# Splitting a row maximum into two bf16 terms by two independent GpSimd operations

**Profiler page.** How to read it: one execution, slowest core, us unless ns; L and a number is a source line. 1 busy time by engine, 2 the same in 40 slices (tenths; PEclk the granted TensorE clock), 3 DMA queues, 4 the chain that set the end, 5 groups by cost and what they waited for, 6 DMA issues and landing times.

```text
span 1019.8 us, 18367 instructions
## 1 busy us (share of the span) xinstructions
PE 656.6 (64%) x5466; PEld 521.1 (51%) x5466; DVE 781.3 (77%) x2356; ACT 592.7 (58%) x868; POOL 562.6 (55%) x969
## 2 busy tenths in 40 slices
PE   2640367887777867958868859788972502956850
PEld 1320045665655645736646647567862501956740
DVE  5798899999799799889979979999647600656561
ACT  3541968678677767766777866876434100534441
POOL 2250465855836747648546655635136077577753
PEclk9785558989987969979879778789995555979895
DMA  8131021121111111111211211112100025444310
GB/s 264 47 63 20 0 42 22 23 42 22 23 36 26 22 21 34 28 21 21 41 22 21 41 22 21 21 22 83 27 1 0 0 106 195 150 133 133 115 36 12
DMA packets 88053, 50.48 MB, mean 49 GB/s; under 512 B 69403, under 2 KB 82078, under 8 KB 87984
## 3 DMA queue, kind: packets, MB, share of 16 engines
q1 hardware_dynamic: 81968, 32.82, 14.3%
q0 software_dynamic: 6016, 16.92, 5.0%
HBM read 21.12 MB, written 12.35 MB: 33 GB/s over the span
## 4 chain that ended last, share of the span: by engine, by line
DVE 40%; PE 22%; issue 15%; POOL 11%; ACT 9%; DVEq 1%; DMA 1%; ACTq 0%; POOLq 0%; SPq 0%
DVE za L1435 12%; PE yps L816 9%; DVE za L1442 7%; DVE zb L1413 5%; PE tra L794 4%; DVE za L1449 3%; POOL out_x L651 3%; ACT za L1153 3%; POOL rows_d L637 3%; PE tra L790 2%; POOL zb L657 2%; PE score L717 1%; PE score L737 1%; POOL var L657 1%; ACT pt L1126 1%
## 5 line engine op out<-in xcount | busy, mean ns | idle before, releaser
L1435 DVE SCALAR_TENSOR_TENSOR za<-za,acb 128x256 f32<-128x256 f32 (+1 forms) x512 | 212.1, 479 | 2.9 <-ACT za L1119 2.9
L816 PE MATMUL yps<-pt,vone 128*72 128x128 f32 x1536 | 199.4, 286 | 0.0
L737 PE MATMUL score<-opd 32*128 32x128 f16 (+1 forms) x1024 | 87.7, 275 | 166.3 <-DVE mxs L1442 97.3
L816 PEld LDWEIGHTS yps<-pt,vone 128*72 128x72 f32 x1536 | 181.6, 151 | 6.6 <-issue 3.8
L1442 DVE CUSTOM_DVE_ANT_0 za<-score,za 128x256 f32<-128x256 f32 (+1 forms) x512 | 150.4, 354 | 21.4 <-DVE za L1435 19.5
L556 POOL CAST mterm<-mxs 128x4 bf16<-128x4 f32 (+1 forms) x96 | 48.2, 502 | 193.5 <-DVE mxs L1442 180.0
L737 PEld LDWEIGHTS score<-opd 32*128 32x128 f16 x1024 | 32.1, 98 | 221.6 <-DVE mxs L1442 110.1
L1413 DVE TENSOR_SCALAR zb<-score 128x1024 f32<-128x1024 f32 x96 | 113.1, 1218 | 29.3 <-issue 25.6
L794 PE MATMUL tra<-ident,za 128*128 128x128 f32 x768 | 134.0, 303 | 0.0
L1153 ACT ACTIVATE za<-zb 128x1024 f32<-128x1024 f32 x96 | 100.4, 1046 | 35.0 <-DVE zb L1413 34.8
L1126 ACT ACTIVATE pt<-tra 128x512 f32<-128x512 f32 x192 | 106.6, 595 | 15.0 <-PE tra L794 12.6
(11 more groups left out here) (213 smaller groups left out, 1205.2 us busy)
## 6 DMA issues: line engine op xcount, KB each, us to landing
rows_d<-za SPq DMA_DIRECT2D x1, 5280.0 KB, 21.3
za<-rows_d SPq DMA_DIRECT2D x10, 528.0 KB, 3.8
za<-in_w,zb POOLq DMA_INDIRECT x40, 3.8
out_x<-zb,za POOLq DMA_INDIRECT x40, 2.3
xin<-in_x SPq DMA_DIRECT2D x1, 512.0 KB, 5.0
opd<-stk SPq DMA_TRANSPOSE x32, 4.3
rows_d<-big,zb POOLq DMA_INDIRECT x32, 2.4
big<-in_wo SPq DMA_DIRECT2D x1, 256.0 KB
```

The source lines that it names most:

```text
L737: last = nc.tensor.matmul(bank2[:, col:col + width], opd[32 * r:32 * r + 32, par, kind, 0, tt, g, :], opd[32 * r:32 * r + 32, par, kind, 1 ...
L816: last = nc.tensor.matmul(yps[0:YW, col:col + P], vflat[:, par, t, first:first + YW], pt[:, k % 4, n * P:(n + 1) * P], start=(k == 0 and n ...
L1435: last = V.scalar_tensor_tensor(v, v, acb[:, par, tt * H + h:tt * H + h + 1], v, ALU.mult, ALU.mult)
```

**Starting point.**

| what | before |
|---|---|
| time, median of 3 | 1026.7 us (1025.67 to 1027.18) |
| profiled execution, its time / its span | 1021.7 us / 1019.8 us |
| VectorE busy | 781.3 us (77%) |
| TensorE busy | 656.6 us (64%) |
| ScalarE busy | 592.7 us (58%) |
| GpSimd busy | 562.6 us (55%) |
| VectorE idle before L1413 | 29.3 us, 25.6 of it issue |
| VectorE idle before L1442 / L1435 / L1449 | 21.4 / 2.9 / 0.6 us |
| L556, L558, L561, L563, L566, each 96 times | median 265, 206, 214, 201, 189 ns |
| GpSimd idle before L556 | 193.5 us, 180.0 of it for the maxima of L1442 |

**Task.**

```python
inner = -einsum(q_hyp[..., :1], k_hyp[..., :1]) + einsum(q_hyp[..., 1:], k_hyp[..., 1:])
dist = arccosh(maximum(-inner, 1.0 + 1e-06))
scores = (1.0 - alpha) * scores_euclid + alpha * (-(dist * dist) / curv_k)
scores = where(causal, scores, -inf)
attn = softmax(scores, axis=-1) * spike_mask
y = einsum('bhts,bhsd->bhtd', attn, v)
```

**Modification.** The first term becomes the upper 16 bits of the f32 maximum, read in place, and the second is the maximum minus these bits, rounded to bf16. Neither needs the other's result. The third term, the two remainders and the four waits between operations go. The selection matrices have two ones a column instead of three, and the transpose and ScalarE's copy handle 8 or 16 rows instead of 12 or 24.

```diff
-                term = [... for i in range(3)]
-                rest = [mrest[:, u, i, 0:nh].rearrange("p (r g) -> p r g", r=2) for i in range(2)]
+                top = mxs[:, par, tt * H:(tt + 1) * H].bitcast(BF16).rearrange("p (g r b) -> p b r g", r=4, b=2)[:, 1]
+                top = top[:, rows[0]:rows[0] + 2, quads[0]:quads[0] + len(quads)]
+                term = [... for i in range(2)]
                 reuse(pool, mt_ps, b * NC_ + c - 1)
                 pool.sem_inc(seen)
-                nc.gpsimd.tensor_copy(term[0], m).then_inc(mt_step, 1)
-                pool.wait_ge(mt_step, k0 + 1)
-                nc.gpsimd.tensor_tensor(rest[0], m, term[0], ALU.subtract).then_inc(mt_step, 1)
-                pool.wait_ge(mt_step, k0 + 2)
-                pool.sem_inc(seen)
-                nc.gpsimd.tensor_copy(term[1], rest[0]).then_inc(mt_step, 1)
-                pool.wait_ge(mt_step, k0 + 3)
-                nc.gpsimd.tensor_tensor(rest[1], rest[0], term[1], ALU.subtract).then_inc(mt_step, 1)
-                pool.wait_ge(mt_step, k0 + 4)
-                pool.sem_inc(seen)
-                nc.gpsimd.tensor_copy(term[2], rest[1]).then_inc(mt_ok, 1)
+                nc.gpsimd.tensor_copy(term[0], top).then_inc(mt_ok, 1)
+                nc.gpsimd.tensor_tensor(term[1], m, top, ALU.subtract).then_inc(mt_ok, 1)
...
-                pe.wait_ge(mt_ok, b * NC_ + c + 1)
+                pe.wait_ge(mt_ok, (b * NC_ + c) * 2 + 2)
                 reuse(pe, mr_ok, b * NC_ + c)
-                nc.tensor.transpose(mxt[0:3 * nh, c % 2, :], mterm[:, c % 2, 0:3 * nh],
+                nc.tensor.transpose(mxt[0:2 * nh, c % 2, :], mterm[:, c % 2, 0:2 * nh],
                                     identb[:, :]).then_inc(mt_ps, 1)
```

More of the change, by code:

```diff
@@ L108, in sandwich @@
         MB = 96
-        mterm = sb("mterm", [P, 2, 3 * 8], BF16)
-        mrest = sb("mrest", [P, 2, 2, 8])
+        mterm = sb("mterm", [P, 2, 2 * 8], BF16)
         mrow = sb("mrow", [P, 2, P], BF16)
@@ L285, in sandwich @@
         mt_ok = sem("mt_ok")
-        mt_step = sem("mt_step")
         mt_ps = sem("mt_ps")
@@ L351, in sandwich @@
         seen = sem("seen")
-        CONSTS = 17
+        CONSTS = 15
         EUC, HYP = 0, 1
@@ L465, in _ @@
             for k, nh in enumerate((4, 8)):
-                on = slice(MB, MB + 3 * nh)
-                at = [ident[on, MB + i * nh:MB + (i + 1) * nh] for i in range(3)]
+                on = slice(MB, MB + 2 * nh)
+                at = [ident[on, MB + i * nh:MB + (i + 1) * nh] for i in range(2)]
                 nc.gpsimd.tensor_tensor(pick[nh][on, :], at[0], at[1], ALU.add).then_inc(const_ok, 1)
-                pool.wait_ge(const_ok, 12 + 3 * k)
-                nc.gpsimd.tensor_tensor(pick[nh][on, :], pick[nh][on, :], at[2], ALU.add).then_inc(const_ok, 1)
-                pool.wait_ge(const_ok, 13 + 3 * k)
+                pool.wait_ge(const_ok, 12 + 2 * k)
                 nc.gpsimd.tensor_scalar(pick[nh][on, :], pick[nh][on, :], -1.0, 0.0, ALU.mult,
@@ L539, in values @@
                 last.then_inc(v_ok, 1)
-            MS = 4
             def split_max(b, par, c):
@@ L547, in split_max @@
                 u = c % 2
-                k0 = (b * NC_ + c) * MS
                 pool.wait_ge(sc_ok, b * NC_ + c + 1)
@@ L551, in split_max @@
                 m = m[:, rows[0]:rows[0] + 2, quads[0]:quads[0] + len(quads)]
-                term = [mterm[:, u, i * nh:(i + 1) * nh].rearrange("p (r g) -> p r g", r=2) for i in range(3)]
-                rest = [mrest[:, u, i, 0:nh].rearrange("p (r g) -> p r g", r=2) for i in range(2)]
+                top = mxs[:, par, tt * H:(tt + 1) * H].bitcast(BF16).rearrange("p (g r b) -> p b r g", r=4, b=2)[:, 1]
+                top = top[:, rows[0]:rows[0] + 2, quads[0]:quads[0] + len(quads)]
+                term = [mterm[:, u, i * nh:(i + 1) * nh].rearrange("p (r g) -> p r g", r=2) for i in range(2)]
                 reuse(pool, mt_ps, b * NC_ + c - 1)
                 pool.sem_inc(seen)
-                nc.gpsimd.tensor_copy(term[0], m).then_inc(mt_step, 1)
-                pool.wait_ge(mt_step, k0 + 1)
-                nc.gpsimd.tensor_tensor(rest[0], m, term[0], ALU.subtract).then_inc(mt_step, 1)
-                pool.wait_ge(mt_step, k0 + 2)
-                pool.sem_inc(seen)
-                nc.gpsimd.tensor_copy(term[1], rest[0]).then_inc(mt_step, 1)
-                pool.wait_ge(mt_step, k0 + 3)
-                nc.gpsimd.tensor_tensor(rest[1], rest[0], term[1], ALU.subtract).then_inc(mt_step, 1)
-                pool.wait_ge(mt_step, k0 + 4)
-                pool.sem_inc(seen)
-                nc.gpsimd.tensor_copy(term[2], rest[1]).then_inc(mt_ok, 1)
+                nc.gpsimd.tensor_copy(term[0], top).then_inc(mt_ok, 1)
+                nc.gpsimd.tensor_tensor(term[1], m, top, ALU.subtract).then_inc(mt_ok, 1)
             def add_roots(s, par, c):
@@ L1128, in evac_max @@
             def evac_max(b, c):
-                rows = slice(MB, MB + 6 * len(CHUNKS[c][2]))
+                rows = slice(MB, MB + 4 * len(CHUNKS[c][2]))
                 act.wait_ge(mt_ps, b * NC_ + c + 1)
                 reuse(act, t_ps, (b * NC_ + c - 1) * 2)
-                nc.scalar.activation(mrow[rows, c % 2, :], mxt[0:6 * len(CHUNKS[c][2]), c % 2, :],
+                nc.scalar.activation(mrow[rows, c % 2, :], mxt[0:4 * len(CHUNKS[c][2]), c % 2, :],
                                      ACT.Copy).then_inc(mr_ok, 1)
```

**Effect.** Change in run time: +3.9%.

The kernel became slower: 1065.03 us median (1063.72 to 1067.23, 4 runs) against 1026.18 us (1022.68 to 1027.18, 4 runs), a ratio of 1.0393 with a 95% interval of 1.0366 to 1.0421. The profiled execution after took 1065.3 us with a span of 1063.4 us.

The account below looks back on a forecast made before the run. The prediction took VectorE to bound the batch loop. Held multiplications +42 us, earlier token work -9 us and the last step about -1 us summed to +32 to +34 us: 1060 us, range 1032 to 1073 us.

Parts of the forecast that it names:

- VectorE bounds the batch loop: Batch loop: VectorE idles only 29.3 us before L1413, 21.4 before L1442, so what lengthens it lengthens the kernel.
- The split of the maxima on GpSimd is slack: GpSimd's split in the batch loop: TensorE does not wait there for its result, mterm.
- L570 would start 1.67 us after the start of VectorE's own addition: GpSimd's addition L570 would start about 497.5 instead of 498.64 in the shown step, inside the L1435 group.
- GpSimd wins: Each L570 would hold VectorE's L1435 for its 2.36 us less about 0.3, +2.05; two per step, 15 steps.
- gets 0.63 back: VectorE's addition L1449 would no longer meet L570, -0.63 us, leaving +1.4 us per L570, +42 us in all.
- The token work: GpSimd's token work starts about 1 us earlier, freeing stretched L1435: about -0.9 in eight steps, -0.3 in others, -9 us.
- the way to the other side: L570 slips past the L1435 group or VectorE keeps its turn: about 1017 us; chance of a faster kernel 0.12.
- The one microsecond given to the unfilled last step: The last, unfilled step of the batch loop saves about 1 us of chain.

**Why the prediction was right, and where a term was off.**

The main cause: in each of the 15 steps in which VectorE multiplies for one batch and clamps for the next, two GpSimd additions of 128x1024 (L570) now start about 1.2 us earlier, inside a group of four VectorE multiplications (L1435, 128x256), and hold it. The multiplications of this shape took 107.4 us before and 170.2 us after. With nothing changed in the old kernel but these additions issued earlier, it took 1062.8 us against 1025.2; the changed kernel, which takes 1065.0, took 1032.3 with them held back to their old place. The prediction had this mechanism and its size. Its smaller terms were off, and that the time of 1060 us came so near is in part luck, as the last points show.

Point by point:

- VectorE bounds the batch loop, so what lengthens it lengthens the kernel. Right in the main, not one for one: in the attention (from the first multiplication to the end of the last, 619.3 us before and 659.9 after) VectorE's busy time rose by 48.0 us and the stretch by 40.6, since 7.4 us of its idle time went. ScalarE's and TensorE's busy time over the whole span moved by 0.9 and 4.6 us.
- The split of the maxima on GpSimd is slack. Right in what matters: five dependent operations became two independent ones and nothing was gained in the loop. With the two additions kept in their old place the shorter split did not make the kernel faster (1032.3 us against 1025.2; about 5 of the 7 us between them are the price of holding the additions back, since each started 0.18 us behind the multiplications).
- L570 would start 1.67 us after the start of VectorE's own addition (L1449, 128x1024) and so inside the multiplications; before, it was 2.81 us. It started 1.63 us after it.
- GpSimd wins and holds the four multiplications for +2.05 us, and L1449, no longer beside L570, gets 0.63 back. Measured +2.10 (3.77 against 1.67) and -0.63 (1.22 against 1.85). Thirty times 1.47 is 44 us, where the prediction had 42. With only one of the two additions of a step held back the kernel took 1045.8 us, between 1032.3 and 1065.0. "Wins" is too strong in general. Beside operations of GpSimd that follow each other without a pause, the two engines took turns, one instruction each. The group of eight multiplications that took 5.42 us in the kernel before shows it: they ran beside three L520 and one L522 (the prediction names L520 alone), of 1.16 to 1.20 us each; the first multiplication took 0.88 us, the next three 1.24 each and the last four 0.34.
- The token work (GpSimd's L491 to L522), which starts about 1 us earlier, gives 9 us back. This term was wrong in sign, and 14 us off. The multiplications of 128x128, which run beside it, took 104.7 us before and 109.4 after. In the steps where VectorE turns its loop they did get shorter, as forecast (5.42 to 4.40 us in one of them), but there are five such steps and the prediction counted eight. In the other steps the prediction took 0.3 us off. But GpSimd's operations now come earlier into the first of the two groups of eight, and the stretched group reaches further into GpSimd's row and meets the next operations too: in one such step the two groups went from 3.31 + 3.24 us to 5.46 + 2.18, +1.1. So the way to the other side that the prediction named, in which the additions do no harm and only the token work and the end count, would not have led to 1017 us either: with the additions kept off the multiplications the kernel took 1032.3 us, or, less the 5 us of the wait, some 1027 (an estimate).
- A term was missing: VectorE's idle time in the attention fell by 7.4 us. Before the clamp it no longer waited for TensorE's products (3.7 us before, none after), and near the end of the attention it waited 3.2 us for them instead of 6.8. This offset about half of the 14 us by which the token term was off. In all the attention became 40.6 us longer and the median 38.9, against a forecast of 32 to 34. Had the idle time stayed, the kernel would have taken some 1072 us (an estimate, 1065.0 + 7.4), at the very end of the range.
- The one microsecond given to the unfilled last step is too small to be seen in this: from VectorE's last statistics of the attention output (764.57 us before, 806.18 after) to the end the two profiled runs took 255.2 and 257.2 us, a difference of 2 us in work that the change does not touch.

The exclusion of the two engines, seen in the profile before at L1449 (1.85 us while L570 ran, 1.22 without), is what the Trainium skill states in SBUF — State Buffer, section "Who interferes with whom": a VectorE instruction with two inputs in SBUF contends with a GpSimd instruction that reads SBUF, since its second input comes through the read interface that the two engines share, and the sharing is an exclusive lock. The trace agrees for the multiplications (+2.10 us beside a GpSimd addition of 2.6) and the additions (1.85 against 1.22). The same section says that a VectorE instruction with at most one SBUF input, outside its two-port modes, does not contend. Here too the trace agrees: L1442 (the addition from PSUM with the row maximum), with one of its two inputs in PSUM, took 93.8 us over its 256 operations of 128x256 in both kernels, though L570 ran beside it before and mostly not after.

**What to carry to other kernels.**

Where VectorE is the bottleneck and shares its tiles' memory with GpSimd, a long GpSimd operation has a right place and a wrong one. Here the addition cost VectorE nothing beside work with one of its inputs in PSUM (93.8 us for L1442 with and without it), and nearly its whole length beside short instructions with two SBUF inputs (2.10 us of 2.36). Before shortening slack work on GpSimd, follow its program to the next long operation and ask what VectorE will be doing at the new start; a chain of small dependent operations can be the delay that keeps it in its place. If the place matters, tie it to it (a wait on VectorE's counter brought back 33 of 39 us here, though it started each addition 0.18 us late and so cost about 5) rather than to the length of unrelated work.

**What the runs showed of the hardware that was not expected.**

- A queue of short VectorE instructions does not protect itself. GpSimd's addition started 0.49 us into a group of four L1435 and finished after 2.59 us (2.36 undisturbed); the third of the four took 2.58 us where the others took 0.47 or 0.48, and the group lost 2.10. Beside several GpSimd operations in a row the two engines alternate: three L1435 of 128x128 took 1.24 us each beside L520 and L522 of 1.20, and 0.34 each without them.
- Very small GpSimd operations cost VectorE nothing that can be seen: a 128x4 subtraction stood beside four L1435 which took 1.67 us with it and without it. The subtraction itself became longer: 0.45 us instead of 0.20.
- Contention feeds itself: a start 1.4 us earlier against VectorE (0.38 instead of 1.75 us into the group) made eight multiplications (L1435, 128x128) 2.15 us longer (5.46 against 3.31), since the stretched group then reached GpSimd operations that had run beside VectorE's PSUM reads before.
